# A post-norm decoder layer on one core: normalising on ScalarE instead of VectorE, small steps on GpSimd

**Profiler page.** One profiled execution on the slowest core, in us unless ns is written; L12 is line 12 of the kernel. 1 busy time (PEld: TensorE's weight loads), 2 busy tenths in 40 slices (PEclk: granted clock), 3 DMA queues, 4 the chain that ended last, 5 costly groups with the idle time before them and its releaser, 6 DMA issues. The chain is left out here.

```text
span 945.6 us, 16322 instructions
## 1 busy us (share of the span) xinstructions
PE 744.3 (79%) x4590; PEld 512.2 (54%) x4590; DVE 690.6 (73%) x3925; ACT 471.5 (50%) x922; POOL 312.7 (33%) x302
## 2 busy tenths in 40 slices
PE   3469723688898885988899686988898788779797
PEld 1024312434666364755666364755666366568685
DVE  4458199589967997689957978589957995995300
ACT  3035712247345853467346653467345745645542
POOL 6000224012423364231423254241422244433353
PEclk9569956569989999989899989989889999979998
DMA  6920104300010026000010117000010001000000
GB/s 177 312 82 2 41 23 126 80 2 7 1 34 2 8 89 140 2 14 1 1 34 1 32 39 168 1 13 2 1 34 1 8 1 35 1 7 1 6 1 6
DMA packets 23736, 36.36 MB, mean 38 GB/s; under 512 B 2399, under 2 KB 21779, under 8 KB 22035
## 3 DMA queue, kind: packets, MB, share of 16 engines
q1 hardware_dynamic: 22923, 28.98, 12.2%
q10 hardware_dynamic: 720, 6.30, 1.8%
HBM read 25.45 MB, written 9.62 MB: 37 GB/s over the span
## 5 line engine op out<-in xcount | busy, mean ns | idle before, releaser
L1051 POOL TENSOR_TENSOR hh<-xe_mem 128x512 f32<-128x512 f32 x128 | 163.7, 1280 | 310.0 <-ACT xe_mem L818 304.5
L1119 DVE TENSOR_REDUCE nmax<-bank 128x1 f32<-128x512 f32 x256 | 166.3, 685 | 94.3 <-PE bank L673 93.6
L1174 DVE MATCH_REPLACE8 Sc<-top_next,Sc 128x77 f32<-128x77 f32 x768 | 161.5, 229 | 0.0
L818 ACT ACTIVATE xe_mem<-bank 128x512 f32<-128x512 f32 x128 | 76.3, 596 | 154.1 <-PE bank L797 153.9
L797 PE MATMUL bank<-x2T,w_sb 128*128 128x256 f32 x512 | 145.3, 410 | 4.6 <-issue 3.2
L803 PE MATMUL bank<-hh,w_sb 128*128 128x256 f32 x512 | 138.8, 395 | 10.5 <-POOL hh L1051 10.5
L797 PE MATMUL bank<-xeT,w_sb 128*128 128x256 f32 x512 | 138.0, 393 | 0.0
L673 PE MATMUL bank<-KS,QS 96*128 96x512 bf16 x256 | 110.0, 456 | 27.8 <-DMA QS<-parts_q 25.5
L871 ACT ACTIVATE pool_mem<-bank 128x512 f32<-128x512 f32 x192 | 106.9, 639 | 36.7 <-PE bank L689 33.2
L803 PEld LDWEIGHTS bank<-hh,w_sb 128*128 128x128 f32 x512 | 99.2, 199 | 34.9 <-POOL hh L1051 16.6
L797 PEld LDWEIGHTS bank<-x2T,w_sb 128*128 128x128 f32 x512 | 102.7, 205 | 28.4 <-issue 8.2
(11 more groups left out here) (135 smaller groups left out, 938.3 us busy)
## 6 DMA issues: line engine op xcount, KB each, us to landing
w_sb<-in_w ACTq DMA_DIRECT2D x3, 2048.0 KB, 24.1
parts_k<-kq_p SPq DMA_DIRECT2D x12, 384.0 KB, 2.9
KS<-parts_k SPq DMA_DIRECT2D x12, 384.0 KB
QS<-parts_q SPq DMA_DIRECT2D x12, 384.0 KB
pool_mem<-parts_qc SPq DMA_DIRECT2D x21, 192.0 KB
parts_q<-kq_p SPq DMA_DIRECT2D x12, 128.0 KB, 1.8
parts_qc<-qc_p SPq DMA_DIRECT2D x24, 64.0 KB, 1.6
pool_mem<-in_x SPq DMA_DIRECT2D x4, 256.0 KB, 3.0
```

The lines of the kernel that those rows point to most:

```text
L818: return nc.scalar.activation(out, in_, ACT.Identity, **more)
L1051: tt(hh[:, i % 2, :], sg[:, i % 2, :], h3s[:, i % 2, :], ALU.mult).then_inc(s["hidden_done"], 1)
L1119: v.tensor_reduce(nmax[:, g, j, t:t + 1], ring[place % RING][:, :], AX.X, ALU.max, negate=True).then_inc(s["maxed"], 1)
L1174: v.match_replace(tile, top, tile, TAKEN).then_inc(s["select_step"], 1)
```

**Timings so far.**

- median of 3 runs: 940.39 us (939.43 to 941.15)
- profiled execution: time, span: 947.46 us, 945.6 us
- mean granted TensorE clock: 0.883
- busy share of the span: TensorE, VectorE, ScalarE, GpSimd: 79%, 73%, 50%, 33%
- VectorE, normalising (three forms of L1090): 33.4 us in 64 steps; idle just before 7.9 us
- VectorE, epsilon (L1085): 7.4 us in 32 steps
- VectorE, splitting the maxima (L1129 to L1132): 14.4 us in 64 steps; idle just before 2.7 us
- GpSimd, power -1/2 (L976): 22.3 us in 32 steps

**Task.**

```
def _layernorm(x, axis=-1, eps=1e-05):
    m = jnp.mean(x, axis=axis, keepdims=True)
    v = jnp.var(x, axis=axis, keepdims=True)
    return (x - m) / jnp.sqrt(v + eps)
...
# end of self-attention: h = out + x
        return (h - mu) * jax.lax.rsqrt(var + LN_EPS) * gamma + beta
...
    x = _layernorm(x + self_attention(x))
    x = _layernorm(x + cross_attention(x, ctx))     # softmax over the 32 best of 77 scores
    x = _layernorm(x + experts(x))                  # comb: weights of the best 2 of 8
    return x
```

**Patch.** Normalising leaves VectorE for ScalarE, as an activation with a scale and a bias for each row: rstd * x + (-mean * rstd). The addition of epsilon goes from VectorE to GpSimd, which also makes the bias (a multiplication and a subtraction from zero, in place of the mean). The splitting of the maxima goes from VectorE to GpSimd, with the two copies written as subtractions of zero. VectorE waits, ahead of writing the residual sum of the next normalising, for the end of the normalising before it, and ahead of the maxima for the splitting of two halves before. The places in the list of steps stay as they were.

```diff
@@ -314,6 +314,8 @@
     "prep_turn": ("xpT_done", lambda x, i: x.batch(1, 1)),
 }
 
+NORMED = {"tail_norm": "norm1_done", "tail_norm2": "x1_done", "join_norm": "x2_done", "ffn_norm": "out_done"}
+
 RING_READ = {
     "max": (1, "maxed", lambda x, i, n: x.nth(i, MT)),
     "exp": (1, "exped", lambda x, i, n: x.nth(i, MT)),
@@ -357,7 +359,8 @@
         ident = sb("ident", [P, P])
         ident_b = sb("ident_b", [P, P], BF16)
         iota = sb("iota", [P, E])
-        neg_half = sb("neg_half", [P, T])
+        constants = sb("constants", [P, 3, T])
+        neg_half, epsilon, zero = (constants[:, n, :] for n in range(3))
         pause = sb("pause", [P, 1])
         wsq = sb("wsq", [P, 8, P])
         WQ, WK, WV, WO, CQ, CK, CV, CO = range(8)
@@ -403,6 +406,7 @@
         mv = sb("mv", [P, T, 2])
         veps = sb("veps", [P, T])
         rstd = sb("rstd", [P, T])
+        shift = mv[:, :, 0]
         x1 = sb("x1", [P, 2, T, P])
         x1T = sb("x1T", [P, U])
 
@@ -834,6 +838,12 @@
                 act.wait_ge(s["kc_rest"], 1)
                 copy(kc_p[:, 1, :], kc_r).then_inc(s["kc_mid"], 1)
 
+            def normalise(dst, ready, finished, x):
+                act.wait_ge(s[ready], x.nth())
+                for t in range(T):
+                    last = copy(dst[:, t, :], hres[:, t, :], scale=rstd[:, t:t + 1], bias=shift[:, t:t + 1])
+                last.then_inc(s[finished], 1)
+
             def walk(steps, before):
                 for name, x, i, place in in_turn(steps, before):
                     if name == "prep_turn":
@@ -881,6 +891,16 @@
                     elif name == "join_back":
                         act.wait_ge(s["join_backed"], x.nth())
                         copy(OnT[:, 1, :], misc[:, 0:U]).then_inc(s["jont_done"], 1)
+                    elif name == "tail_norm":
+                        normalise(hn, "rstd1_done", "norm1_done", x)
+                    elif name == "tail_norm2":
+                        ge(act, "jresid_done", x.unit(1, -1))
+                        normalise(x1[:, x.par], "rstd2_done", "x1_done", x)
+                    elif name == "join_norm":
+                        ge(act, "yresid_done", x.unit(1, -1))
+                        normalise(x2[:, x.par], "rstd3_done", "x2_done", x)
+                    elif name == "ffn_norm":
+                        normalise(yo, "rstd4_done", "out_done", x)
                     elif name == "tail_turn":
                         act.wait_ge(s["tail_turned"], x.nth())
                         copy(x1T[:, :], misc[:, 0:U]).then_inc(s["x1T_done"], 1)
@@ -953,7 +973,9 @@
             link, done = chained(pool, "pool_step")
             nc.gpsimd.memset(QS[64:P, :, :].bitcast(U32), 0).then_inc(s["queries_clear"], 1)
             pool.wait_ge(s["queries_clear"], 1)
-            link(nc.gpsimd.memset(neg_half[:, :], -0.5))
+            link(nc.gpsimd.memset(neg_half, -0.5))
+            link(nc.gpsimd.memset(epsilon, EPS))
+            link(nc.gpsimd.memset(zero, 0.0))
 
             def context():
 
@@ -973,7 +995,10 @@
             def inverse_root(ready, result, x):
 
                 pool.wait_ge(s[ready], x.nth())
-                tt(rstd[:, :], veps[:, :], neg_half[:, :], ALU.pow).then_inc(s[result], 1)
+                link(tt(veps[:, :], mv[:, :, 1], epsilon, ALU.add))
+                link(tt(rstd[:, :], veps[:, :], neg_half, ALU.pow))
+                link(tt(shift, shift, rstd[:, :], ALU.mult))
+                tt(shift, zero, shift, ALU.subtract).then_inc(s[result], 1)
 
             def walk(steps, before):
                 for name, x, i, place in in_turn(steps, before):
@@ -1012,6 +1037,19 @@
 
                         pool.wait_ge(s["tail_turned"], x.nth())
                         tt(x1[:, x.par], x1[:, x.par], brow[:, CBO, :].unsqueeze(1).to_broadcast([P, T, P]), ALU.add).then_inc(s["x1_biased"], 1)
+                    elif name == "split_max":
+                        pool.wait_ge(s["maxed"], x.nth(HT * i + HT - 1, MT))
+
+                        ge(pool, "max_turned", x.nth(i - 2, 2))
+
+                        whole = nmax[:, 2 * i:2 * i + 2, :, :].rearrange("p s j t -> p t j s")
+                        part = nparts[:, i].rearrange("p t a (j s) -> p t a j s", s=2)
+                        rest = nrest[:, :, :].rearrange("p t (j s) -> p t j s", s=2)
+                        none = zero.unsqueeze(2).unsqueeze(3).to_broadcast([P, T, H // 4, 2])
+                        link(tt(part[:, :, 0], whole, none, ALU.subtract))
+                        link(tt(rest, whole, part[:, :, 0], ALU.subtract))
+                        link(tt(part[:, :, 1], rest, none, ALU.subtract))
+                        tt(part[:, :, 2], rest, part[:, :, 1], ALU.subtract).then_inc(s["max_split"], 1)
                     elif name == "tail_query":
                         pool.wait_ge(s["qc_hi"], x.nth())
                         _, plain, rest = query_memory(x)
@@ -1081,21 +1119,19 @@
                 link(last)
                 for t in range(T):
                     last = v.bn_aggr(mv[:, t, :], stats[:, t, :])
-                link(last)
-                v.tensor_scalar(veps[:, :], mv[:, :, 1], EPS, None, ALU.add).then_inc(s[ready], 1)
-
-            def normalise(dst, ready, finished, x):
-                dve.wait_ge(s[ready], x.nth())
-                for t in range(T):
-                    last = v.tensor_scalar(dst[:, t, :], hres[:, t, :], mv[:, t, 0:1], rstd[:, t:t + 1], ALU.subtract, ALU.mult)
-                last.then_inc(s[finished], 1)
+                last.then_inc(s[ready], 1)
 
             def walk(steps, before):
 
 
+                normed = next(((NORMED[name], x) for name, x, i in reversed(before or []) if name in NORMED), None)
                 chosen = -16 * next((i % 4 for name, x, i in steps if name == "select"), 0)
                 passed = 0
                 for name, x, i, place in in_turn(steps, before):
+                    if name in ("tail_project", "join_project", "ffn_out") and normed:
+                        dve.wait_ge(s[normed[0]], normed[1].nth())
+                    if name in NORMED:
+                        normed = (NORMED[name], x)
                     if name == "prep_project":
                         dve.wait_ge(s["v_proj"], x.batch(1, 1))
 
@@ -1115,21 +1151,11 @@
                             context()
                     elif name == "max":
                         dve.wait_ge(s["scores"], x.nth(i, MT))
+                        if i % HT == 0:
+                            ge(dve, "max_split", x.nth(i // HT - 2, 2))
                         g, j, t = i // 8, i % 8 // 2, i % 2
                         v.tensor_reduce(nmax[:, g, j, t:t + 1], ring[place % RING][:, :], AX.X, ALU.max,
                                         negate=True).then_inc(s["maxed"], 1)
-                    elif name == "split_max":
-                        dve.wait_ge(s["maxed"], x.nth(HT * i + HT - 1, MT))
-
-                        ge(dve, "max_turned", x.nth(i - 2, 2))
-
-                        whole = nmax[:, 2 * i:2 * i + 2, :, :].rearrange("p s j t -> p t j s")
-                        part = nparts[:, i].rearrange("p t a (j s) -> p t a j s", s=2)
-                        rest = nrest[:, :, :].rearrange("p t (j s) -> p t j s", s=2)
-                        link(v.tensor_copy(part[:, :, 0], whole))
-                        link(v.tensor_tensor(rest, whole, part[:, :, 0], ALU.subtract))
-                        link(v.tensor_copy(part[:, :, 1], rest))
-                        v.tensor_tensor(part[:, :, 2], rest, part[:, :, 1], ALU.subtract).then_inc(s["max_split"], 1)
                     elif name in ("tail_flip", "join_flip"):
                         k, ready, finished = (0, "tail_flipped", "on_done") if name == "tail_flip" else (1, "join_flipped", "jon_done")
                         dve.wait_ge(s[ready], x.nth())
@@ -1144,13 +1170,9 @@
                                         ALU.add).then_inc(s["resid_done"], 1)
                         dve.wait_ge(s["resid_done"], x.nth())
                         moments(hres, "var1_done", x)
-                    elif name == "tail_norm":
-                        normalise(hn, "rstd1_done", "norm1_done", x)
                     elif name == "tail_stats":
                         dve.wait_ge(s["mid_done"], x.nth())
                         moments(hres, "var2_done", x)
-                    elif name == "tail_norm2":
-                        normalise(x1[:, x.par], "rstd2_done", "x1_done", x)
                     elif name == "first_max":
 
                         dve.wait_ge(s["sc_done"], x.nth(7, 8))
@@ -1194,8 +1216,6 @@
                                         ALU.add).then_inc(s["jresid_done"], 1)
                         dve.wait_ge(s["jresid_done"], x.nth())
                         moments(hres, "var3_done", x)
-                    elif name == "join_norm":
-                        normalise(x2[:, x.par], "rstd3_done", "x2_done", x)
                     elif name == "gate_logits":
```

(3 more changed lines are left out.)

**Effect.** The kernel now needs 0.62% more time.

The changed kernel takes 946.24 us (median of 11 runs, 940.11 to 952.63) against 941.15 us in 11 runs of the kernel before (937.23 to 942.94). The ratio is 1.0062, with a 95% interval of 1.0034 to 1.009: slower by about 0.6%. The forecast was 926 us, and the time lies on the other side of the old one.

A forecast was written before the change was run, and what follows sets the result against it. The prediction took VectorE to set the pace in the second half of every 256-token unit, TensorE in the other. From 940 us it took 18 us for relief and added 4 us for longer chains: 926 us, between 905 and 953.

The forecast's parts named there:

- The relief of VectorE: VectorE sheds 55 us, 67 us with idle time; some 4.5 us a unit falls in VectorE-bound stretches; 18 us off.
- half of the relief counts: Of some 4.5 us a unit in VectorE-bound stretches, half was counted, as engines trade places: 18 us off.
- The longer chain: Each of 32 normalising chains grows by about 0.25 us: 8 us, half of it on the path, 4 us added.
- the credit: In each chain, two ScalarE normalising steps at 392 ns each, where 519 ns stood, save 0.25 us.
- the estimate for the three: Three small GpSimd steps beside the 696 ns power in each chain: 0.8 us with the handovers.
- The sum: Whole kernel: 940 us, less 18 us for VectorE's relief, plus 4 us for longer chains, gives 926 us.
- the strongest way to the other side: In-order ScalarE stands at each normalising, delaying TensorE: 1.5 us for each of 32 against 30 us gain, 958 us; slower 0.29.

**Why the prediction was wrong.**

The main cause: the last of the four normalisings, put on ScalarE at its old place, makes ScalarE stand idle in the middle of the exponentials, and this costs about 20 us, more than the 16 us that the rest of the change wins. With the same work on the same engines and only this step put later, behind exponentials that it had held up, the kernel took 926.34 us instead of 946.24 us. With this step alone moved to ScalarE, and all else as before, it took 962.86 us against 942.11 us; with this step alone taken back to VectorE, 929.1 us.

- **The relief of VectorE, forecast at 18 us.** Borne out in size, as far as it can be seen. VectorE lost 54.6 us of busy time (690.6 to 636.0 us), as counted beforehand (55 us), and what reaches the end of the kernel is of the forecast size: without the ill-placed wait the whole change is worth 942.11 - 926.34 = 15.8 us, where the relief less the longer chains, 18 - 4 = 14 us, had been forecast. No run measures the two terms apart, nor that half of the relief counts, which was a guess. With the splitting of the maxima alone back on VectorE the changed kernel took 953.69 us, some 7 us more, but in part because ScalarE's wait got longer (5.31 us instead of 4.38 us).

- **The longer chain, forecast at 0.25 us for each normalising.** The new steps were priced well, the credit was not. Three GpSimd steps at 195 ns with handovers of some 0.08 us stand beside the power of 0.69 us, 1.5 us from the first to the end of the last; the estimate for the three was 0.8 us, and it was met. But ScalarE's step took 486 ns in the mean, where 392 ns had been forecast, so that against VectorE's 519 ns two steps save 0.07 us and not 0.25 us. By the same sum a chain grows by 0.82 - 0.23 - 0.08 - 0.07 = 0.44 us. The kernel with the last step put later keeps all of this and is faster than before, so the chain is not what made the change slow.

- **The sum, 940 - 18 + 4 = 926 us.** Here lies the failure: it has no term for what stands behind the moved step on its new engine. The prediction named the mechanism as the strongest way to the other side (ScalarE, working in order, stands at each normalising until the statistics are through) and left it out of the sum; it gave 29% to a slower kernel. Its price there, 1.5 us for each of 32 normalisings against a gain of 30 us, which would have made 958 us, was also wrong in kind. ScalarE did stand idle for about that long, 54.5 us in all or 1.7 us a normalising, but half of that is not what made the change slow: the waits ahead of the second and third normalising, 27.4 us in all, are still there in the kernel of 926.34 us, which is faster than the kernel before. What does is the last normalising, and in five places only: the stretch from the transposed experts' sum to the second half of the exponentials took 71.5 us in five stages in the changed kernel and 51.8 us with the step put later, 2.6 to 5.0 us a stage. TensorE's granted clock was lower there too (0.67 against 0.90 in the mean), but 17.4 of these 19.7 us are there already when the first exponential behind the step starts.

- **Why this wait and not the others.** In the kernel before, the list has the copy of the experts' sum and the normalising of it at almost the same place (31 and 31, or 30 and 32). While VectorE did the normalising, that place was harmless: VectorE had itself computed the statistics of this sum just before, and waited 0.80 us for GpSimd's power in the sixth unit. On ScalarE the step follows the copy that *starts* the chain, so ScalarE waits for all of it: TensorE's transpose, VectorE's turn, four GpSimd steps, 4.38 us in the same unit (1.33 us in two of the five units, where two exponentials stand between). Behind it stand exponentials whose scores lie ready in PSUM, and TensorE, which needs those banks, waits for ScalarE (1.48 and 2.21 us in that unit). Two things could have been read before the change and were not used: the list's places, which give the distance of a step from what it needs, and ScalarE's work at that place, exponential after exponential.

The Trainium skill (Perfetto Trace Analysis, Sequencer Loop) says that an engine's instruction is pushed into a queue and waits for its semaphores. This case's trace agrees: exponentials of the same engine, ready 4 us earlier, ran only behind the normalising that waited 4.38 us.

- **Where VectorE's free time went.** It turned into waiting for TensorE: the idle time ahead of taking up the attention values grew from 37.0 to 68.5 us. With the step put later it is 47.2 us.

Left open: how much the remaining waits of ScalarE ahead of the second and third normalising cost, since no kernel moved those places.

**What to carry to other kernels.**

When a step moves to another engine, its place in that engine's order has to move too. Look up what the new engine does right behind that place, and how far back the step's last input is made; a wait that was short in the old engine's queue, because that engine had itself made the input, can be the length of the whole chain in the new one. Here the same change made the kernel 0.6% slower with the last normalising at its old place, and 1.7% faster with it seven places later (six in every other unit).

**What the runs showed of the hardware.**

VectorE's normalising of two tiles could take far longer than its shortest steps (330 ns each). In the kernel before, VectorE and GpSimd, in the order of time:

```profile
517.86 1.90 POOL L1043 TENSOR_TENSOR xe_mem<-x,comb 128x1024 f32<-128x1024 f32 x1
```

```profile
517.93 2.16 DVE L1090 TENSOR_SCALAR yT<-hres,mv,rstd 128x128 f32<-128x128 f32 x2 [0.80 <-POOL rstd L976]
```

VectorE began 0.07 us after a wide GpSimd step and was through 0.33 us after that step's end (517.86 + 1.90 = 519.76 us; 517.93 + 2.16 = 520.09 us), the length of one undisturbed step. In the fifth unit, away from that step, the same pair took 0.60 us. ScalarE takes 0.88 us for the two tiles after the change, and did so in the sixth unit beside the same GpSimd step. VectorE's searches for maxima (MAX8) are not slowed by that step: in the changed kernel eight of them take 1.22 us beside it, as do the eight ahead of it.

```profile
516.90 1.22 DVE L1181 MAX8 top_first_sb<-Sc 128x8 f32<-128x77 f32 x8
518.18 1.22 DVE L1181 MAX8 top_first_sb<-Sc 128x8 f32<-128x77 f32 x8
```

```profile
518.38 1.90 POOL L1081 TENSOR_TENSOR xe_mem<-x,comb 128x1024 f32<-128x1024 f32 x1
```

The Trainium skill (SBUF — State Buffer, SBUF: two separate sides) says that GpSimd shares a pair of ports with VectorE's steps of some kinds (those in a two-port mode, or with two inputs from SBUF beside a GpSimd step that reads SBUF), and that whichever starts first holds the pair for its whole instruction while the other is blocked. The trace of this case fits that, with 2.16 us for two steps beside the 1.90 us step. That the normalising is of such a kind is not shown, and no run here set out to show it.
